# Attention with a padded key tail: the new keys of four units share one turned tile, and K is turned one step earlier

**Profiler page.** How to read it: one execution, slowest core, us unless ns; L and a number is a source line. 1 busy time by engine, 2 the same in 40 slices (tenths; PEclk the granted TensorE clock), 3 DMA queues, 4 the chain that set the end, 5 groups by cost and what they waited for, 6 DMA issues and landing times.

```text
span 202.6 us, 3468 instructions; the slowest of 8 cores (199.3 to 202.6 us)
## 1 busy us (share of the span) xinstructions
PE 181.7 (90%) x1156; PEld 149.9 (74%) x1156; DVE 125.6 (62%) x342; ACT 115.3 (57%) x307; POOL 59.6 (29%) x119
## 2 busy tenths in 40 slices
PE   4430989999997999999999999999999999999993
PEld 3420248444442556699999999999999999999993
DVE  1061024191499689999886787877877786247770
ACT  2006010352456477788876777777778776548761
POOL 4760010001122244470401524440366440002220
PEclk9999999999999999999999999999999999999999
DMA  3999899999999947978698895517324934006501
GB/s 75 298 314 309 255 281 311 335 340 346 303 315 327 349 117 256 265 309 294 218 291 281 264 336 188 236 26 265 152 97 136 353 70 183 3 0 205 209 0 52
DMA packets 6768, 45.41 MB, mean 224 GB/s; under 512 B 960, under 2 KB 1472, under 8 KB 2912
## 3 DMA queue, kind: packets, MB, share of 16 engines
q1 hardware_dynamic: 4416, 24.13, 36.6%
q0 software_dynamic: 2192, 20.97, 30.7%
q10 hardware_dynamic: 144, 0.10, 0.2%
HBM read 44.41 MB, written 0.26 MB: 221 GB/s over the span
## 4 chain that ended last, share of the span: by engine, by line
PE 72%; DMA 21%; issue 2%; POOL 1%; DVE 1%; ACT 1%; ACTq 0%; DVEq 0%
PE ps L823 56%; DMA w_in<-in_l_w 14%; PE ps L966 8%; PE ps L938 7%; DMA w_exp<-in_l_w,e_idx 7%; POOL w_exp L328 1%; PE ps L919 1%; DMA ids<-in_ids 1%; DVE sm L721 1%; ACT pr L495 0%; ACT k_hi L486 0%; PE ps L857 0%; DVE x_t L618 0%; ACT l_tok L439 0%; ACT r_out L567 0%
## 5 line engine op out<-in xcount | busy, mean ns | idle before, releaser
L823 PE MATMUL ps<-pt,v_buf 128*128 128x128 f32 x320 | 41.0, 275 | 0.0
L823 PEld LDWEIGHTS ps<-pt,v_buf 128*128 128x128 f32 x320 | 38.2, 192 | 0.2 <-issue 0.2
L757 DVE TENSOR_TENSOR k_lo<-ps,k_hi 128x512 fp32r<-128x512 f32 x32 | 22.1, 690 | 16.5 <-ACT k_hi L486 16.5
L823 PE MATMUL ps<-w_in,x_t 128*128 128x512 f32 x64 | 29.1, 594 | 1.4 <-DMA w_in<-in_l_w 1.4
L504 ACT COPY pt<-ps 128x640 f32<-128x640 f32 x32 | 22.2, 692 | 9.5 <-PE ps L966 9.5
L263 POOL TENSOR_TENSOR w_lo<-w_in,w_hi 128x512 fp32r<-128x512 f32 x11 | 14.5, 1320 | 38.7 <-ACT w_hi L521 27.8
L495 ACT ACTIVATE pr<-sm,sm_min 128x544 f32<-128x544 f32 x32 | 24.1, 753 | 0.1
L453 ACT ACTIVATE sq_out<-ps 128x128 f32<-128x128 f32 x40 | 11.1, 278 | 22.8 <-PE ps L823 21.8
L721 DVE CUSTOM_DVE_ANT_0 sm<-ps,mask 128x544 f32<-128x544 f32 x32 | 22.9, 716 | 1.0 <-issue 0.5
L966 PE MATMUL ps<-consts_sb,pr 128*128 128x128 f32 x160 | 22.7, 272 | 0.0
L823 PE MATMUL ps<-k_hi,qo_hi 128*128 128x288 f32 x64 | 21.7, 339 | 0.8 <-DVE sm_min L721 0.7
(11 more groups left out here) (102 smaller groups left out, 319.6 us busy)
## 6 DMA issues: line engine op xcount, KB each, us to landing
w_in<-in_l_w SPq DMA_DIRECT2D x16, 1024.0 KB, 11.3
w_more<-in_l_w SPq DMA_DIRECT2D x4, 1024.0 KB, 22.6
w<-in_l_w SPq DMA_DIRECT2D x1, 1024.0 KB, 8.4
v_buf<-v_tok SPq DMA_DIRECT2D x4, 128.0 KB, 15.3
w2a<-in_l_a SPq DMA_DIRECT2D x1, 320.0 KB, 6.7
x_t<-in_x_t SPq DMA_DIRECT2D x1, 256.0 KB, 2.8
w0b<-in_l_b SPq DMA_DIRECT2D x1, 256.0 KB, 5.4
w0a<-in_l_a SPq DMA_DIRECT2D x1, 256.0 KB, 5.8
```

What stands on the lines that cost most here:

```text
L757: nc.vector.tensor_tensor(k_lo[:, s % 2, 0:L], ps[:, KT_BANK[s]], k_hi[:, s % 2, 0:L].bitcast(F32), ALU.subtract).then_inc(k_lo_done, 1)
L823: return nc.tensor.matmul(o, lhsT, rhs, start=start, stop=stop)
```

**Starting point.**

| what | value |
|---|---|
| time, median of 3 runs | 203.48 us (203.27 to 203.59) |
| the profiled execution | 204.38 us, span of its slowest core 202.6 us |
| spans of the 8 cores | 199.3 to 202.6 us, granted clock 1.0 on each |
| TensorE matmul busy, whole span | 181.7 us (90%) |
| TensorE busy, 100 to 160 us of the span | 60.00 of 60.00 us |
| VectorE busy in that stretch | 44.65 us |
| ScalarE busy in that stretch | 45.24 us |
| VectorE busy, 80 to 100 us | 18.93 of 20.00 us |
| TensorE busy, 190 to 202.6 us | 9.50 of 12.60 us |

**Computes.**

```python
q = rope(rmsnorm(x @ Wq.T)); k = rope(rmsnorm(x @ Wk.T)); v = x @ Wv.T
k_all = concat([k_cache[block_table], k], axis=1)     # 512 + 32 keys
v_all = concat([v_cache[block_table], v], axis=1)
scores = where(valid, einsum('bqhd,bkhd->bhqk', q, k_all) * SCALE, -1e30)
probs = softmax(scores)
o = einsum('bhqk,bkhd->bqhd', probs, v_all)
return x + einsum('bse,de->bsd', o.reshape(b, s, HQ * D), Wo)
```

**Modification.** The turned tile of the new keys is no longer made for each unit. VectorE writes the 32 normalised new-key probabilities of a unit into its quarter of `pr_new`, and every fourth unit this whole tile is turned once, copied once and multiplied by four tiles of `v_new`, in which only the 32 rows of the matching unit are not zero. The output of four units gathers in one PSUM bank (two banks alternate), and its two halves are taken over with one 128 x 512 instruction each. The copy of the turned probabilities narrows from 640 to 512 columns, and the division becomes two instructions. From unit 7 on TensorE turns K of unit s+2 directly behind scores(s); VectorE reduces scores(s) first and then makes the low half of unit s+2, and ScalarE takes the exponential ahead of the copy. The residual is added behind the loop, in another bank.

```diff
 # VectorE
 normalise(s):
-                nc.vector.tensor_scalar(pr[:, p, 0:KEYS], pr[:, p, 0:KEYS], row_inv[:, p:p + 1], None,
+                g, u = s // GROUP, s % GROUP
...
+                nc.vector.tensor_scalar(pr_new[:, g % 2, seq(u)], pr[:, p, L:KEYS], row_inv[:, p:p + 1], None, ALU.mult)
+                nc.vector.tensor_scalar(pr[:, p, 0:L], pr[:, p, 0:L], row_inv[:, p:p + 1], None,
                                         ALU.mult).then_inc(p_normed, 1)
...
+            def o_low(g):
+                dve.wait_ge(o_hi_done, g + 1)
+                nc.vector.tensor_tensor(group(qo_lo, g), ps[:, GROUP_BANK[g]].rearrange("p (k n) -> p k n", k=GROUP),
+                                        group(qo_hi, g).bitcast(F32), ALU.subtract).then_inc(o_lo_done, 1)
...
-                if s + 1 < UNITS:
+                if s <= DEEP:
                     split_k_low(s + 1)
                 if s < 4 or 6 < s < UNITS:
                     reduce(s)
+                if s >= DEEP and s + 2 < UNITS:
+                    split_k_low(s + 2)
...
                     normalise(s - 1)
-                o_low(s - 3)
+                if (s - 3) % GROUP == GROUP - 1:
+                    o_low((s - 3) // GROUP)
 # ScalarE
+            for s in range(3, DEEP):
+                split_k_high(s + 1)
...
+                copy_pt(s - 2)
+                if s - 2 == GROUP - 1:
+                    copy_new(0)
+                if s - 3 == GROUP - 1:
+                    o_high(0)
+                exponentials(s)
+            split_k_high(DEEP + 1)
+            for s in range(DEEP, UNITS + 3):
+                if s + 2 < UNITS:
+                    split_k_high(s + 2)
+                if s < UNITS:
+                    exponentials(s)
                 if s < UNITS + 2:
                     copy_pt(s - 2)
+                    if (s - 2) % GROUP == GROUP - 1:
+                        copy_new((s - 2) // GROUP)
+                if (s - 3) % GROUP == GROUP - 1:
+                    o_high((s - 3) // GROUP)
 # TensorE
 turn_p(s):
-                for c in range(KCH):
-                    o = ps[:, PT_A, tile(c)] if c < VCH else ps[:, PT_B, 0:P]
-                    ins = nc.tensor.transpose(o, pr[:, s % 2, tile(c)], ident)
+                for c in range(VCH):
+                    ins = nc.tensor.transpose(ps[:, PT_A, tile(c)], pr[:, s % 2, tile(c)], ident)
                 ins.then_inc(p_turned, 1)
+                g, u = s // GROUP, s % GROUP
+                if u == GROUP - 1:
+                    if g:
+                        pe.wait_ge(new_copied, g)
+                    nc.tensor.transpose(ps[:, PT_B, 0:P], pr_new[:, g % 2], ident).then_inc(new_turned, 1)
 values(s):
...
+                for c in range(VCH):
+                    ins = mm(o[:, tile(u)], v_buf[b % 2][:, c, tile(k)], pt[:, s % 2, tile(c)],
+                             u == 0 and c == 0, False)
                 ins.then_inc(pv_done, 1)
+                if u == GROUP - 1:
+                    pe.wait_ge(vn_in[b], 16 * GROUP)
+                    pe.wait_ge(new_copied, g + 1)
+                    for j in range(GROUP):
+                        ins = mm(o[:, tile(j)], v_new[:, b % 2, g % (HK // GROUP), j], pt_new[:, g % 2],
+                                 False, j == GROUP - 1)
+                    ins.then_inc(group_done, 1)
 the loop:
                 scores(s)
+                if s >= DEEP and s + 2 < UNITS:
+                    turn_k(s + 2)
...
                 turn_p(s - 2)
                 if s > 3:
                     values(s - 3)
-                if s + 2 < UNITS:
+                if s < DEEP:
                     turn_k(s + 2)
-                if s == HK:
-                    add_residual()
-
+
+            add_residual()
```

More of the change, by code:

```diff
@@ L31 @@
 KEYS = L + S
-KCH = -(-KEYS // P)
-KPAD = KCH * P
+GROUP = P // S
+DEEP = 7
 VCH = L // P
@@ L106, in build @@
         v_tok = sb("v_tok", [HK * HD])
+        v_new = sb("v_new", [2, HK // GROUP, GROUP, HD])
         qo_hi, qo_lo = sb("qo_hi", [HK, T, REP], F32R), sb("qo_lo", [HK, T, REP], F32R)
@@ L128, in build @@
         mask = place("mask", [2, KEYS])
-        pr = place("pr", [2, KPAD])
-        pt = place("pt", [2, KPAD])
+        pr, pr_new = place("pr", [2, KEYS]), place("pr_new", [2, P])
+        pt, pt_new = place("pt", [2, L]), place("pt_new", [2, P])
         attn_end = at[0]
@@ L140, in build @@
         first = at[0]
-        keys[0], v_buf[0] = place("k_buf0", [VCH, HK * HD]), place("v_buf0", [KCH, HK * HD])
+        keys[0], v_buf[0] = place("k_buf0", [VCH, HK * HD]), place("v_buf0", [VCH, HK * HD])
         second = at[0]
-        keys[1], v_buf[1] = place("k_buf1", [VCH, HK * HD]), place("v_buf1", [KCH, HK * HD])
+        keys[1], v_buf[1] = place("k_buf1", [VCH, HK * HD]), place("v_buf1", [VCH, HK * HD])
         caches_end = at[0]
@@ L171, in build @@
         PROJ = [m % 4 for m in range(NPRO - 4)] + [O_BANK, SUM_BANK, O_BANK, 3]
+        GROUP_BANK = [(O_BANK, SUM_BANK)[g % 2] for g in range(UNITS // GROUP)]
+        Y_BANK = 2
         TURN = [(PT_A, PT_B)[n % 2] for n in range(KB + QB - 2)] + [SUM_BANK] * 2
@@ L202, in build @@
         qk_turned, qk_stored, v_copied = sem("qk_turned"), sem("qk_stored"), sem("v_copied")
-        v_padded, pr_padded, mask_done, kn_lo_done, kn_placed, kt_done = (
-            sem("v_padded"), sem("pr_padded"), sem("mask_done"), sem("kn_lo_done"), sem("kn_placed"), sem("kt_done"))
+        v_padded, mask_done, kn_lo_done, kn_placed, kt_done = (
+            sem("v_padded"), sem("mask_done"), sem("kn_lo_done"), sem("kn_placed"), sem("kt_done"))
+        new_turned, new_copied, group_done = sem("new_turned"), sem("new_copied"), sem("group_done")
         q_lo_done, k_hi_done, k_lo_done = sem("q_lo_done"), sem("k_hi_done"), sem("k_lo_done")
@@ L241, in block_ready, with group @@
             return w_ready[m % WRING], 16 * max(m // WRING, 1)
+        def group(ap, g):
+            h = g % (HK // GROUP)
+            return ap[:, GROUP * h:GROUP * (h + 1), seq(GROUP * g // HK)].rearrange("p k t h -> p k (t h)")
         def unit(ap, s):
@@ L287, in load_new_values @@
             def load_new_values(b):
-                sp.wait_ge(v_copied, VB)
-                sp.wait_ge(v_padded, b % 2 + 1)
                 if b >= 2:
-                    sp.wait_ge(pv_done, HK * (b - 1))
-                sp.dma_start(v_buf[b % 2][0:S, VCH], v_tok[S * b:S * (b + 1)]).then_inc(vn_in[b], 16)
+                    sp.wait_ge(group_done, HK // GROUP * (b - 1))
+                for u in range(GROUP):
+                    sp.dma_start(v_new[seq(u), b % 2, :, u],
+                                 v_tok[seq(b)].rearrange("p (g u d) -> p g u d", u=GROUP, d=HD)[:, :, u]).then_inc(vn_in[b], 16)
             for m in range(NPRO + OB):
@@ L311, in _ @@
                 if m == NPRO - 1:
+                    sp.wait_ge(v_padded, 1)
+                    sp.wait_ge(v_copied, VB)
+                    sp.wait_ge(proj_done, NPRO - 1)
                     load_new_values(0)
@@ L335, in _ @@
                     gather(w_exp[:, b, kcs].rearrange("p k n -> p (k n)"), a[table], e_idx[:, b:b + 1], exp_in[h])
-            nc.gpsimd.memset(v_buf[0][:, VCH], 0.0).then_inc(v_padded, 1)
+            nc.gpsimd.memset(v_new[:].rearrange("p b g u d -> p (b g u d)"), 0.0).then_inc(v_padded, 1)
             pool.wait_ge(idx_ready, 2)
@@ L342, in gather_values @@
             def gather_values(b):
-                gather(v_buf[b % 2][:, 0:VCH].rearrange("p c n -> p (c n)"), a["v_rows"], kv_idx[:, b:b + 1], v_in[b])
+                gather(v_buf[b % 2][:].rearrange("p c n -> p (c n)"), a["v_rows"], kv_idx[:, b:b + 1], v_in[b])
             def split_high_ahead(c):
@@ L365, in _ @@
             pool.wait_ge(l1_done, 1)
-            nc.gpsimd.memset(v_buf[1][:, VCH], 0.0).then_inc(v_padded, 1)
             pool.wait_ge(idx_ready, 3)
@@ L492, in exponentials @@
                     act.wait_ge(p_turned, s - 1)
-                else:
-                    act.wait_ge(pr_padded, 1)
                 nc.scalar.activation(pr[:, s % 2, 0:KEYS], sm[:, s % 2], ACT.Exp,
@@ L503, in copy_pt, with copy_new, o_high @@
                     act.wait_ge(pv_done, s - 1)
[L504 to L510, removed]
+                nc.scalar.copy(pt[:, s % 2], ps[:, PT_A]).then_inc(pt_copied, 1)
+            def copy_new(g):
+                act.wait_ge(new_turned, g + 1)
+                if g >= 2:
+                    act.wait_ge(group_done, g - 1)
+                nc.scalar.copy(pt_new[:, g % 2], ps[:, PT_B, 0:P]).then_inc(new_copied, 1)
+            def o_high(g):
+                act.wait_ge(group_done, g + 1)
+                nc.scalar.copy(group(qo_hi, g), ps[:, GROUP_BANK[g]].rearrange("p (k n) -> p k n", k=GROUP)).then_inc(o_hi_done, 1)
             def split_high(c):
@@ L548, in _ @@
             exponentials(2)
-            for s in range(3, UNITS + 3):
-                if s + 1 < UNITS:
-                    split_k_high(s + 1)
```

(48 more changed lines are left out.)

**Predicted.** The prediction took TensorE as the bound from about 85 us on. It summed -2.6 us for tiles, +1.2 for waits and -0.3 for old waits partly gone to -1.7 us, giving 201.8 us, range 200.5 to 203.1.

**After the run.** The kernel now needs 0.76% less time.

The changed kernel takes 202.05 us (median of 5 runs, 201.86 to 202.50) against 203.42 us before (5 runs, 203.03 to 203.59); the ratio is 0.9924, 95% interval 0.9906 to 0.9943. It is faster by 0.6 to 0.9%, inside the predicted range of 200.5 to 203.1 us. In some executions a die has a lower granted clock and its cores take longer; such runs are left out of every time here (two, of 228.47 and 232.5 us, in experiment 3).

The account below looks back on a forecast made before the run.

Parts of the forecast that it names:

- TensorE is the bound, and its work is what counts: From about 85 us on, TensorE sets the time: 2.86 us of work per unit, 2.78 us after the change.
- 24 turned tiles fewer, 2.6 us: In TensorE's chain, 32 turned tiles go and one per group of four comes: 24 at 0.11 us, 2.6 us saved.
- the lighter work of ScalarE and VectorE was off the path: In the attention units, what ScalarE and VectorE save does not count towards the time; no size given.
- moves work without removing any: On TensorE, turning K earlier only shifts work and removes none; no gain was counted.
- the reduction would now come straight behind the scores: On VectorE, the reduction follows the scores directly; before, it ended only some 0.15 us ahead of the next ones.
- A hiccup of 0.8 to 1.2 us where the order changes: In iterations 6 and 7, TensorE waits 0.8 to 1.2 us at the change of order.
- ScalarE's wait for the first group: In iteration 6, ScalarE waits for the whole first group of values before its exponential; part of 0.8 to 1.2 us.
- the two low halves of K in one iteration and the next mask: In iteration 7, VectorE makes two low halves (0.69 us each) around unit 7's reduction, then the mask (0.8 us).
- 0.2 us more at the second mask: At VectorE's second mask, TensorE waits another 0.2 us.
- The old waits of 0.7 us partly gone, -0.3 us: Between 80 and 176 us, TensorE's 0.7 us of waits for VectorE partly go, counted as -0.3 us.
- the second division in the steady unit: In VectorE's steady unit, division with reciprocal and extra small instruction takes about 0.75 us, within 2.4 of 2.78 us.
- The forecast's rival: VectorE's backlog after iteration 7 stays; each group's output half delays the next reduction 0.5 us: 205.5 us, chance slower 0.07.

Follow-up runs that it names:

- experiment 3: The kernel before with the new order of K, reduction and exponential from unit 7 on and nothing shared: 203.42 and 204.51 us, against 203.60 us before.

**Why the prediction was right, and where its terms were off.**

**TensorE is the bound, and its work is what counts: right.** The forecast took the work of a unit on TensorE (2.86 us) as the time per unit. After the change four units take 11.06 us instead of 11.4, and TensorE is still busy for all of the 59 us from 106 to 165.

**24 turned tiles fewer, 2.6 us: right, and this is the main cause of the gain.** The new keys of four units share one turned tile, so 24 of 32 such tiles fall away. With one turned tile put back in each of those 24 units, and nothing else changed, the kernel took 204.34 us against 202.05, and TensorE's stretch from the projections to the last output matmul grew by 2.44 us (129.92 to 132.36). With them back it is even 0.36% slower than the kernel before, 203.60 us beside it (interval 0.18 to 0.54%): the lighter work of ScalarE and VectorE was off the path, as forecast.

**The new order (K turned one step earlier, from unit 7 on) moves work without removing any: right, but the forecast undersold its part.** It said that the reduction would now come straight behind the scores, and left open what the old order would have done. With the new keys shared and the old order kept, the kernel took 207.24 us (ratio to before 1.0175). There the exponential, both halves of K and the reduction follow each other, and the 0.59 us take-over of a group's output stands in front of them; TensorE waits 3.4 us in 8 waits, each group of four units takes 11.97 us instead of 11.06, and the stretch is 4.54 us longer than in the changed kernel. With the new order alone and nothing shared two runs took 203.42 and 204.51 us against 203.60 before, and the stretch was 131.63 us against 131.55. So the order gains nothing by itself and is what lets the fewer tiles count. Which part of it does so (K turned earlier, the reduction ahead of K's low half, the exponential ahead of the copy and the take-over) was not separated.

**A hiccup of 0.8 to 1.2 us where the order changes: right in size at the low edge, half right in its cause.** With the output of the first group taken over two iterations later, the stretch shortens by 0.76 us and the wait at unit 8 vanishes. So it was ScalarE's wait for the first group, which the forecast named; the two low halves of K in one iteration and the next mask, which it named too, are still there in that run and stop nothing. With the new order alone and nothing shared, unit 8 has no listed wait either (TensorE busy for 8.00 of 8.00 us from 98 to 106). The profile lists only 0.40 us of idle time for the stop. From start to start it is 0.65 us, and the turned probabilities right behind lose 0.11 us more.

**0.2 us more at the second mask: wrong.** It lies in the 59 us in which TensorE never stops.

**The old waits of 0.7 us partly gone, -0.3 us: this step failed.** The listed waits grew from 0.7 to 1.5 us. At the end of the attention a stop did go, where the last unit's scores started 0.17 us late (0.41 us with the overlap of the records). But the first wait, the scores of unit 2 for the reduction of unit 1, grew from 0.48 to 0.88 us; it lies ahead of unit 7, where the new order begins, and the forecast gave no reason why it should shrink. Of the 0.40 us, 0.11 are the missing turned tile, without which TensorE only arrives earlier: with one tile per unit put back the wait was 0.77 us. The rest is read from VectorE's rows: from the reciprocal to the instruction behind the division takes 1.23 us instead of 0.60, and slack behind it leaves 0.29 us of that at the reduction. In a steady unit two instructions take only 0.13 us more than one (0.74 instead of 0.61); here a GpSimd addition gets in between, and the second one takes 0.46 to 0.48 us longer. With their order swapped for unit 0 the wide one took 0.49 us instead of 0.96 and the narrow one 0.70 instead of 0.24, and TensorE's wait stayed. The wait of unit 4's scores is 0.24 us, where 0.13 us of idle time stood before. The forecast had costed the second division in the steady unit, where VectorE has time, and not in the first units, where it is busy for 18.93 of 20 us.

**The sum.** Forecast -2.6 + 1.2 - 0.3 = -1.7 us. Measured on TensorE's stretch: 129.92 - 131.55 = -1.63. By the terms: -2.62 for the tiles, +0.76 for the hiccup, +0.40 for the first wait, +0.11 for unit 4, +0.17 for a late start of turned tiles near 164 us (four took 0.61 us instead of 0.44), -0.41 for the stop that went: -1.59. The medians differ by 1.37 us and the ratio says 1.2 to 1.9; what is between them and the stretch lies before or behind it, and no run here split that up. That the time came out so near the forecast is partly luck: a hiccup taken 0.2 us too large, a second mask that costs nothing and a wait taken with the wrong sign cancel in part.

**The way in which it could have been slower did not come.** The forecast's rival was that each group's wide output half holds back the next reduction. In this order it does not. In the old order each group does hold the reduction back, through ScalarE's take-over ahead of the exponential and not through a backlog of VectorE, and the kernel took 207.24 us.

**What to carry to other kernels.**

Where one engine is busy without a gap, count the instructions it no longer has to issue (here 24 tiles, 2.6 us), and take off the stops at the seams where the order of work changes (here 0.8 us) and in the units ahead of the steady part (0.5 us). Before a period is shortened, add up the ring of the other engines (here exponential, two halves of K and reduction, 2.7 us in a period of 2.86): an order with 0.15 us to spare may have to be changed together with the work. Measure a stop from start to start, and not by the listed idle time. Splitting one VectorE instruction in two was dear here just where VectorE was full and GpSimd at work beside it (0.63 us instead of 0.13), so cost it there and not only in the steady loop.

**What the runs showed of the hardware that was not expected.**

- A tensor_scalar of 128 x 512 took 0.96 us instead of 0.48 on all 8 cores, once in 32 times, when a GpSimd addition of two SBUF tensors began just before it. With a narrow and a wide one in the other order the narrow one took 0.70 instead of 0.24. A single one of 128 x 544 at the same place took 0.50 to 0.51 us on all 8 cores before, and there the GpSimd addition stretched from 0.73 to 1.03 us.
- A stop of TensorE costs more than its listed idle time: one listed as 0.40 us was 0.65 us from start to start, as the records of neighbouring matmuls overlap by 0.25 us in a stream. The six score matmuls behind it took 0.82 us to the start of the next instruction, and 0.83 us without a stop. Taking this stop away shortened the stretch by 0.76 us; the last 0.11 us lie around the turned tiles behind it.
